# Four fused layers on one core: decays by threes, the whole opening convolution on TensorE, and 1/sqrt as exp(-ln/2)

## The chip, the cores and the metric

The kernel runs on one core of a Trainium2 chip. The metric is device time in microseconds (us) of one launch, lower is better. The engines are named as in the profile: PE (TensorE matmuls; PEld its weight loads), DVE (VectorE), ACT (ScalarE), POOL (GpSimd), SP (SyncE, which issues the DMAs).

## The reference, cut to what matters

Eight images of 192 channels and 48 x 48 positions pass through four layers in float32. Layer 0 is a state-space block: a projection to 384 channels, a 3 x 3 depthwise convolution, a selective scan with 16 states per channel over the 2,304 positions, a layer norm, a gate, a projection and an instance norm.

```python
conv  = depthwise3x3(xin, conv_w) + conv_b
u     = silu(conv)
delta = softplus(dt + dt_proj_b)
h_t   = exp(delta_t * A) * h_(t-1) + delta_t * u_t * B_t     # per channel and state
y_t   = sum over states of h_t * C_t  + u_t * D
out   = (y - mean) * rsqrt(var + EPS) * ln_g + ln_b
out   = (out * silu(z)) @ out_proj, 1x1 fuse, instance norm, + x
```

Layer 1 is a masked depthwise convolution whose taps come from a pooled MLP. Layer 2 is a layer norm, a Fourier mixer (rows and columns DFT, a small gelu MLP on each frequency, inverse) and an MLP. Layer 3 is a layer norm, a sedenion product on 4 x 4 windows, a projection and an MLP. Layers 2 and 3 hold four token layer norms per image.

## The kernel before, in words

**Pieces and steps.** The scan of an image is cut into 6 pieces of 384 positions (TT). A piece has 3 channel blocks of 128 (ND) and 16 states, that is 24 steps (`scan`), each for one block and a pair of states. In a step DVE makes the inputs (L700), runs two hardware scans (L725) and multiplies by C (L705); PE adds the two products into PSUM with two identity matmuls (L763). For ADDED[n] of the 24 steps DVE adds the two products itself (L710) and PE needs one matmul instead of two. The work buffer `hw` is a ring of 3, so the inputs of step n+1 wait until PE has added step n-2. ACT makes the decays exp(delta * A) (L661), two per step, in groups of DG = 2 steps (4 activations) into a ring of 4; a piece begins with AHEAD = 2 steps made at the end of the block before.

**Around the scan.** While piece j is scanned, `finish` completes piece j-1 (mean by PE, variance, rstd, gate z, output projection) and `prepare` makes piece j+1 (input projection L531, convolution, x_proj L552, dt L560, softplus L590 to L596, delta and delta*u L616, L620). In `finish` the rstd is a Sqrt on ACT (L842) followed by a reciprocal on DVE (L822). In `layer_norm` it is the same pair on 96 x 24 values (L1142, L1124). The convolution has 9 taps per channel block; on DVE each tap is one instruction (L610, then 8 of L613), on PE it is a matmul with a diagonal of the tap's weights (L543), followed by a Silu on ACT (L576). `conv_on_pe` puts one of the three blocks on PE.

**Blocks.** The program is a row of blocks; all engines meet at the end of each (L226). The opening has a setup block, a block p0 (scan of piece 0 beside `setup_sedenion`), five blocks j1 to j5, and one called last (scan of the next image's piece 0 beside an instance norm). Then each image has 6 slices (`image`): slice n runs a sixth of layers 1 to 3 of image b beside a scan of a piece of image b+1. Slice 0 holds the masked convolution, the first norm, rows and columns of the DFT and the first frequencies; slice 1 is frequencies alone; slice 2 the inverse, a norm and half an MLP; slice 3 the other half, a norm, the transforms and products; slice 4 the corrections and a projection; slice 5 a norm and an MLP. Images 0 to 5 run all six with scans, image 6 has scans in slices 0 to 4, image 7 has none.

**What sets the order.** Every engine's stream is written out in advance: each stage yields due times between 0 and 1, and `merged` sorts all stages' instructions of a block by them. The tables SHARES, LAG, BEND, SIDE, ADDED and INSTANCE hold these positions. An engine executes its stream strictly in order; a semaphore wait blocks all that stands behind it.

## Time and profile before

| | |
|---|---|
| median of 3 runs | 9012.83 us (9000.92 to 9014.3) |
| the profiled execution | 9010.97 us; span of its instructions 9009.2 us |
| busy, share of the span | DVE 6984.2 us (78%), PE 7012.3 us (78%), ACT 4576.7 us (51%), POOL 1223.4 us (14%) |
| mean granted TensorE clock | 0.846 |
| HBM traffic | 57 GB/s over the span |

A busy share is an average over 56 blocks with different limits. The idle time of an engine before an instruction is put down to what released it; a TensorE clock of 1.00 in a stretch is the full level (2.4 GHz), 0.50 the half (1.2 GHz). A matmul of the program shows as two PE instructions (xcount).

### The profile page before, as it was taken

How to read it: one execution, taken by the hardware profiler on the slowest of the kernel's cores; microseconds unless marked ns; L12 is line 12 of the kernel's file. 1: busy time of each engine (PE TensorE's matmuls, PEld its weight loads, DVE VectorE, ACT ScalarE, POOL GpSimd, SP SyncE). 2: the span in 40 equal slices, each digit the busy share in tenths (PEclk: the TensorE clock that was granted, in tenths of full speed). 3: DMA queues.
4: the chain of work that ended last, by engine and by line, in shares of the span. 5: the costliest groups of instructions: out<-in, count | busy, mean ns of one | idle time of the engine just before them, and what ended most of it. 6: DMA issues, size and time to landing. Idle time of an engine off the chain costs nothing. (4 is left out here: it accounts for less than half of the span.)

```text
span 9009.2 us, 82429 instructions
## 1 busy us (share of the span) xinstructions
PE 7012.3 (78%) x29178; PEld 4209.4 (47%) x29178; DVE 6984.2 (78%) x10404; ACT 4576.7 (51%) x6985; POOL 1223.4 (14%) x1262
## 2 busy tenths in 40 slices
PE   5666777887779878797787877788777987878769
PEld 3232325753347424563256532565335742456258
DVE  6999789887898778978689878987789887894141
ACT  2444575456644565454753656445664456543421
POOL 1222111111111111111111111111111111110000
PEclk7898788887889878898788978888788987889889
DMA  2222222221221222212112222222212121221010
GB/s 73 72 66 70 59 59 62 58 64 52 57 64 50 66 56 58 67 55 70 46 53 67 60 62 60 58 59 63 56 54 69 48 63 56 58 69 42 23 38 16
DMA packets 195307, 517.63 MB, mean 57 GB/s; under 512 B 16142, under 2 KB 75196, under 8 KB 189212
## 3 DMA queue, kind: packets, MB, share of 16 engines
q1 hardware_dynamic: 194876, 512.11, 20.3%
q8 instruction: 244, 4.00, 0.2%
q14 instruction: 187, 1.52, 0.1%
HBM read 434.20 MB, written 77.86 MB: 57 GB/s over the span
## 5 line engine op out<-in xcount | busy, mean ns | idle before, releaser
L725 DVE TENSOR_TENSOR_SCAN scan_work<-decay,state,scan_work 128x384 f32<-128x384 f32 x2304 | 2210.5, 1000 | 3.3
L763 PE MATMUL psum<-scan_work,ident 128*128 128x384 f32 x3056 | 1487.5, 595 | 871.5 <-DVE scan_work L710 581.2
L755 POOL COPY state<-scan_work 128x2 f32<-128x2 f32 x1152 | 1196.1, 1038 | 6729.0 <-DVE scan_work L725 6729.0
L661 ACT ACTIVATE decay<-delta,A 128x384 f32<-128x384 f32 x2304 | 1227.5, 604 | 575.8 <-DVE scan_work L725 421.4
L700 DVE TENSOR_TENSOR scan_work<-delta_u,b_and_c 128x768 f32<-128x768 f32 x1152 | 1091.1, 947 | 496.7 <-PE psum L763 340.7
L763 PEld LDWEIGHTS psum<-scan_work,ident 128*128 128x128 f32 x3056 | 602.4, 221 | 1502.1 <-DVE scan_work L710 755.1
L705 DVE TENSOR_TENSOR scan_work<-scan_work,b_and_c 128x768 f32<-128x768 f32 x1152 | 1098.3, 953 | 32.8
L1666 PE MATMUL psum<-arena 96*96 96x144 f32 x6016 | 790.7, 291 | 117.2 <-PEq L226 117.2
L1666 PEld LDWEIGHTS psum<-arena 96*96 96x96 f32 x6016 | 772.8, 166 | 183.8 <-issue 161.9
L1401 PE MATMUL psum<-arena,fc_tiles 32*128 32x368 f32 (+1 forms) x2400 | 488.6, 664 | 275.8 <-ACT arena L1434 215.6
L1434 ACT ACTIVATE arena<-psum,fc1b 128x1104 f32<-128x1104 f32 (+1 forms) x400 | 473.1, 1183 | 320.0 <-PE psum L1401 317.6
L613 DVE SCALAR_TENSOR_TENSOR u<-conv_in,conv_w,u 128x384 f32<-128x384 f32 x1032 | 597.0, 607 | 0.1
L1250 DVE TENSOR_TENSOR arena<-psum,arena 96x192 f32<-96x192 f32 x384 | 132.8, 346 | 462.0 <-PE psum L1222 460.9
L661 ACT ACT_TABLE_LOAD x352 | 451.6, 1283 | 18.3 <-DVE scan_work L725 9.0
L1209 PE MATMUL psum<-arena,f 96*128 96x384 f32 x1152 | 429.5, 519 | 22.5 <-ACT arena L1240 17.8
L1401 PEld LDWEIGHTS psum<-arena,fc_tiles 32*128 32x128 f32 x2400 | 166.3, 232 | 571.1 <-ACT arena L1434 406.9
L1209 PE MATMUL psum<-arena,m 96*128 96x384 f32 x1152 | 397.8, 494 | 38.2 <-ACT arena L1240 28.7
L1417 PE MATMUL psum<-arena,fc_tiles 128*32 128x368 f32 (+1 forms) x2400 | 412.0, 597 | 19.2 <-ACT arena L1434 19.2
L1222 PE MATMUL psum<-m,arena 128*96 128x192 f32 x2304 | 419.3, 338 | 8.5 <-DVE arena L1250 8.5
L710 DVE TENSOR_TENSOR scan_work<-scan_work 128x384 f32<-128x384 f32 x776 | 419.0, 540 | 3.3 <-issue 1.8
L1222 PEld LDWEIGHTS psum<-m,arena 128*96 128x96 f32 x2304 | 386.7, 170 | 62.3 <-issue 46.0
L1222 PE MATMUL psum<-f,arena 128*96 128x192 f32 x2304 | 401.0, 332 | 2.0 <-DVE arena L1250 1.8
(166 smaller groups left out, 9405.0 us busy)
## 6 DMA issues: line engine op xcount, KB each, us to landing
b_and_c<-bc_scratch SPq DMA_DIRECT2D x384, 768.0 KB, 5.1
arena<-w_hat_scratch SPq DMA_DIRECT2D x8, 2304.0 KB, 12.9
arena<-w_minus_scratch SPq DMA_DIRECT2D x40, 432.0 KB, 4.0
fused_scratch<-gates SPq DMA_DIRECT2D x48, 288.0 KB, 2.9
arena<-fused_scratch SPq DMA_DIRECT2D x8, 1728.0 KB, 12.8
arena<-in_x SPq DMA_DIRECT2D x8, 1728.0 KB, 13.8
spec_in_scratch<-arena SPq DMA_DIRECT2D x48, 288.0 KB, 3.5
arena<-spec_out_scratch SPq DMA_DIRECT2D x16, 864.0 KB, 10.1
```

Of the source, the lines that this page charges most:

```text
L613: nc.vector.scalar_tensor_tensor(acc, src, wt, acc, ALU.mult, ALU.add).then_inc(conv, 1)
L661: nc.scalar.activation(k.a[:, n % DEEP, sub, :], of.delta[:, m, :], ACT.Exp, scale=k.A[:, at:at + 1]).then_inc(sem, 1)
L700: nc.vector.tensor_tensor(k.hw[:, n % 3, :, :], piece.du[:, m, :].unsqueeze(1).to_broadcast([128, 2, TT]), k.bc[:, p % 2, 0, :, :], ALU.mu ...
L705: nc.vector.tensor_tensor(k.hw[:, n % 3, :, :], k.hw[:, n % 3, :, :], k.bc[:, (n // ND) % 2, 1, :, :], ALU.mult).then_inc(product if n in ...
L725: nc.vector.tensor_tensor_scan(k.hw[:, n % 3, sub, :], k.a[:, n % DEEP, sub, :], k.hw[:, n % 3, sub, :], k.state[:, at:at + 1], ALU.mult, ...
L755: nc.gpsimd.tensor_copy(k.state[:, m * NS + 2 * p:m * NS + 2 * p + 2], k.hw[:, n % 3, :, TT - 1]).then_inc(kept, 1)
L763: last = nc.tensor.matmul(piece.acc[m][:, 0:TT], k.t["ident"][:], k.hw[:, n % 3, sub, :], start=p == 0 and sub == 0, stop=p == NS // 2 - 1 ...
L1209: last = nc.tensor.matmul(k.P[:, n % 2, 0:Q], t[w1][:, kc, m * 128:m * 128 + 128], src[:, kc, 4 * (begin + j):4 * (begin + j) + 4, :].rear ...
L1222: last = nc.tensor.matmul(k.P[0:96, 2 + n % 2, 0:C], k.hid[:, j % 2, m, w * 96:w * 96 + 96], t[w2][:, m, :], start=m == 0, stop=m == NF - 1)
L1401: last = nc.tensor.matmul(k.P[:, t, 0:cols], k.W1[32 * t:32 * t + 32, at:at + 128], k.spec[32 * t:32 * t + 32, c0:c0 + cols], start=True, ...
L1434: nc.scalar.activation(k.fh[:, n % 2, :, 0:cols], k.P[:, 0:TILES, 0:cols], ACT.Gelu, bias=k.t["fc1b"][:, 0:1]).then_inc(gel, 1)
L1666: last = nc.tensor.matmul(k.P[0:96, n % 4, q * NW:q * NW + NW], k.wsed[:, kc, i ^ kk, mo * 96:mo * 96 + 96], k.cw[:, kc, i, :], start=m == ...
```

## The change

Six things: (1) decays are made for three steps at a time (DG and AHEAD are 3, the ring holds 6); (2) the rstd of `finish` and of `layer_norm` is a Ln and an Exp with scale -0.5, both on ACT, and the DVE reciprocal is gone (the instance norm keeps its own); (3) from block j1 to the end of the opening `prepare` puts all three channel blocks of the convolution on PE (n_pe = 3), with 18 more diagonals that ACT writes into the arena in p0; (4) in the slices the one block on PE moves from slice 3 to slice 0; (5) ADDED falls from 112 to 89 steps per image; (6) the tables of positions have other numbers.

```diff
+    def conv_diagonal(self, m, tap):
+        if m == ND - 1:
+            return self.conv_diag[:, tap, :]
+        return self.arena[:, (9 * m + tap) * 128:(9 * m + tap) * 128 + 128]
...
+    def scalar(act):
+        for m in range(ND - 1):
+            for tap in range(9):
+                yield .3 + .03 * (9 * m + tap)
+                nc.scalar.activation(k.conv_diagonal(m, tap), k.t["ident"][:], ACT.Copy,
+                                     scale=k.t["conv_w"][:, m * 9 + tap:m * 9 + tap + 1]).then_inc(diagonals, 1)
...
-def prepare(k, piece, work, loaded, conv_on_pe=True, banks_free=None):
+def prepare(k, piece, work, loaded, n_pe=1, banks_free=None):
...
+        for third in range(n_pe):
+            m = n_dve + third
+            for tap in range(9):
+                yield .15 + (.3 if n_pe == 1 else .4) * (third + tap / 9) / n_pe
+                if tap == 0:
+                    pe.wait_ge(copied, m + 1)
+                    bank_free(pe, ND + third)
...
+        for third in range(n_pe):
+            yield .5 if n_pe == 1 else .2 + .4 * (third + 1) / n_pe
+            act.wait_ge(conv_pe, third + 1)
+            nc.scalar.activation(piece.u[:, n_dve + third, :], bank(ND + third)[:, 0:TT], ACT.Silu,
...
-AHEAD = 2
+AHEAD = ND
...
-    DG = 2
+    DG = ND
...
-        yield .45
-        dve.wait_ge(root, 1)
-        nc.vector.reciprocal(rs, rs).then_inc(rstd, 1)
...
-        nc.scalar.activation(rs, bank(VAR)[:, 0:TT], ACT.Sqrt, bias=k.eps[:]).then_inc(root, 1)
+        nc.scalar.activation(rs, bank(VAR)[:, 0:TT], ACT.Ln, bias=k.eps[:]).then_inc(root, 1)
+        act.wait_ge(root, 1)
+        nc.scalar.activation(rs, rs, ACT.Exp, scale=-.5).then_inc(rstd, 1)
...
-        dve.wait_ge(root, 1)
-        nc.vector.reciprocal(k.rs[:], k.rs[:]).then_inc(rinv, 1)
...
-        nc.scalar.activation(k.rs[:], k.rs[:], ACT.Sqrt, bias=k.eps[0:96, :], scale=1.0 / C).then_inc(root, 1)
+        nc.scalar.activation(k.rs[:], k.rs[:], ACT.Ln, bias=k.eps[0:96, :], scale=1.0 / C).then_inc(root, 1)
+        act.wait_ge(root, 1)
+        nc.scalar.activation(k.rs[:], k.rs[:], ACT.Exp, scale=-.5).then_inc(rinv, 1)
...
-          (0.8, 86.1, 4.1),
+          (1.2, 85.3, 4.1),
...
-ADDED = (22, 24, 10, 24, 24, 8)
+ADDED = (19, 11, 11, 16, 24, 8)
...
-CONV_ON_PE = (3,)
+CONV_ON_PE = (0,)
...
-        k.together(*piece_streams(k, work, ps[j], ps[j - 1], (ps[j + 1], 0) if j + 1 < NT else (ps[0], 1)))
-    k.together(*piece_streams(k, work, ps[0], ps[NT - 1], (ps[1], 1)), instance_norm(k, ps[NT - 1], {}))
+        k.together(*piece_streams(k, work, ps[j], ps[j - 1], (ps[j + 1], 0) if j + 1 < NT else (ps[0], 1), n_pe=ND))
+    k.together(*piece_streams(k, work, ps[0], ps[NT - 1], (ps[1], 1), n_pe=ND), instance_norm(k, ps[NT - 1], {}))
...
-        a_all = k.sb("decay", [128, 8 * TT])
+        a_all = k.sb("decay", [128, 12 * TT])
```

The change puts the instructions in another order. Line numbers of the changed kernel lie 11 to 12 higher in `prepare` and `scan`, 9 to 11 higher behind it.

First place: PE in the opening's block j2, from the first convolution matmul. L543 before and L556 now are the diagonal products, L763 and L775 the scan's sums, L552 and L564 x_proj. Before:

```order
L543 MATMUL psum<-conv_in,conv_diagonals 128x384
L763 MATMUL psum<-scan_work,ident 128x384 x2
L543 MATMUL psum<-conv_in,conv_diagonals 128x384 x3
L763 MATMUL psum<-scan_work,ident 128x384 x2
L543 MATMUL psum<-conv_in,conv_diagonals 128x384 x2
L763 MATMUL psum<-scan_work,ident 128x384 x2
L543 MATMUL psum<-conv_in,conv_diagonals 128x384 x2
L763 MATMUL psum<-scan_work,ident 128x384 x2
L543 MATMUL psum<-conv_in,conv_diagonals 128x384
L763 MATMUL psum<-scan_work,ident 128x384 x4
L552 MATMUL psum<-u,w_xp 44x384 x3
```

And now:

```order
L556 MATMUL psum<-conv_in,arena 128x384 x2
L775 MATMUL psum<-scan_work,ident 128x384 x2
L556 MATMUL psum<-conv_in,arena 128x384 x6
L775 MATMUL psum<-scan_work,ident 128x384 x2
L556 MATMUL psum<-conv_in,arena 128x384 x5
L775 MATMUL psum<-scan_work,ident 128x384 x2
L556 MATMUL psum<-conv_in,arena 128x384 x5
L775 MATMUL psum<-scan_work,ident 128x384 x2
L556 MATMUL psum<-conv_in,conv_diagonals 128x384 x5
L775 MATMUL psum<-scan_work,ident 128x384 x2
L556 MATMUL psum<-conv_in,conv_diagonals 128x384 x4
L775 MATMUL psum<-scan_work,ident 128x384 x2
```

Where 9 diagonal products stood between the sums of six steps, 27 now stand, five or six ahead of each pair of sums.

Second place: ACT in the opening's block j2, from the group of decays before the rstd of `finish`. L661 before and L673 now are the decays, L842 and L851 the first half of the rstd, L846 and L857 the Silu of the gate. Before:

```order
L661 ACTIVATE decay<-delta,A 128x384 x4
L842 ACT_TABLE_LOAD
L842 ACTIVATE scan_rstd<-psum,eps 128x384
L846 ACT_TABLE_LOAD
L846 ACTIVATE gates<-psum 128x384 x2
```

And now:

```order
L673 ACTIVATE decay<-delta,A 128x384 x6
L851 ACT_TABLE_LOAD
L851 ACTIVATE scan_rstd<-psum,eps 128x384
L853 ACT_TABLE_LOAD
L853 ACTIVATE scan_rstd<-scan_rstd 128x384
L857 ACT_TABLE_LOAD
L857 ACTIVATE gates<-psum 128x384 x2
```

The Exp stands right behind the Ln, with a table load of its own.

Third place: ACT in slice 1, a stretch in its middle. L1434 before and L1445 now are the gelus of the frequencies. Before:

```order
L661 ACT_TABLE_LOAD
L661 ACTIVATE decay<-delta,A 128x384 x4
L1434 ACT_TABLE_LOAD
L1434 ACTIVATE arena<-psum,fc1b 128x3x368 x3
L1448 ACTIVATE arena<-psum 96x368
L661 ACT_TABLE_LOAD
L661 ACTIVATE decay<-delta,A 128x384 x4
L1434 ACT_TABLE_LOAD
L1434 ACTIVATE arena<-psum,fc1b 128x3x368 x3
```

And now:

```order
L673 ACT_TABLE_LOAD
L673 ACTIVATE decay<-delta,A 128x384 x6
L1445 ACT_TABLE_LOAD
L1445 ACTIVATE arena<-psum,fc1b 128x3x368 x4
L1459 ACTIVATE arena<-psum 96x368
L1445 ACTIVATE arena<-psum,fc1b 128x3x368 x3
```

Seven gelus now follow one another where a group of decays with its two table loads cut them before.

## Rows read from the trace of the kernel before

**Rows 1.** Busy time by stretch: columns named in the first row; x is instructions.
```profile
core 0: us, PE busy (x) PEld busy (x) DVE busy (x) ACT busy (x) POOL busy (x), PEclk, DMA share, GB/s
248.00:793.00 545.00, 355.14 (x870) 164.80 (x870) 536.20 (x645) 260.56 (x420) 127.25 (x128) 0.90 0.21 64
793.00:911.90 118.90, 76.35 (x174) 34.96 (x174) 113.24 (x146) 58.30 (x88) 21.78 (x26) 0.84 0.25 74
```
**Rows 2.** The same view, slices 0 to 5 of image 3.
```profile
4114.20:4326.70 212.50, 153.72 (x476) 66.72 (x476) 147.84 (x226) 108.09 (x169) 28.96 (x28) 0.76 0.23 59
4326.70:4483.30 156.60, 121.47 (x508) 40.66 (x508) 123.47 (x162) 125.16 (x155) 23.64 (x25) 0.82 0.15 47
4483.30:4651.70 168.40, 136.16 (x500) 79.15 (x500) 147.95 (x244) 90.47 (x136) 22.23 (x25) 0.86 0.23 61
4651.70:4836.70 185.00, 127.69 (x518) 85.96 (x518) 173.89 (x241) 84.83 (x148) 31.67 (x26) 0.80 0.24 73
4836.70:4999.00 162.30, 151.93 (x956) 130.03 (x956) 141.32 (x222) 67.08 (x119) 26.37 (x27) 0.97 0.19 55
4999.00:5181.20 182.20, 159.80 (x620) 108.67 (x620) 141.72 (x222) 106.96 (x155) 25.61 (x26) 0.92 0.21 58
```
**Rows 3.** Waits of DVE, blocks j1 to last: us in total, times, longest.
```profile
DVE scan_work L700 <- PEq L226: 13.8, 6, 12.2
```
**Rows 4.** Waits of DVE, slices with scans, images 0 to 6.
```profile
DVE scan_work L700 <- PE psum L763: 340.7, 152, 8.0
DVE arena L1250 <- PE psum L1222: 200.4, 74, 12.7
DVE delta L616 <- ACT delta L596: 146.8, 20, 11.4
```
**Rows 5.** DVE groups of block j2: xcount | busy us, mean ns | idle before.
```profile
L725 DVE TENSOR_TENSOR_SCAN scan_work<-decay,state,scan_work 128x384 f32<-128x384 f32 x48 | 46.1, 1003 | 0.0
L705 DVE TENSOR_TENSOR scan_work<-scan_work,b_and_c 128x768 f32<-128x768 f32 x24 | 23.2, 965 | 1.4
L700 DVE TENSOR_TENSOR scan_work<-delta_u,b_and_c 128x768 f32<-128x768 f32 x24 | 22.6, 940 | 0.3 <-PEq L226 0.3
L613 DVE SCALAR_TENSOR_TENSOR u<-conv_in,conv_w,u 128x384 f32<-128x384 f32 x16 | 9.3, 611 | 0.0
L822 DVE RECIPROCAL scan_rstd<-scan_rstd 128x384 f32<-128x384 f32 x1 | 2.5, 2526 | 0.0
L610 DVE TENSOR_SCALAR u<-conv_in,conv_w,vec 128x384 f32<-128x384 f32 x2 | 1.0, 476 | 0.0
```
**Rows 6.** Timeline of PE, block j2: start us, us, x of PE instructions.
```profile
418.64 2.10 PE L543 MATMUL psum<-conv_in,conv_diagonals 128*128 128x384 f32 x6
422.29 1.56 PE L763 MATMUL psum<-scan_work,ident 128*128 128x384 f32 x4 [1.55 <-DVE scan_work L705]
```
**Rows 7.** Timeline of ACT, block j2, around the Sqrt of `finish`.
```profile
374.66 1.28 ACT L842 ACT_TABLE_LOAD   x1
375.95 0.58 ACT L842 ACTIVATE scan_rstd<-psum,eps 128x384 f32<-128x384 f32 x1
```
**Rows 8.** Groups of the whole span: DVE's additions, diagonals made by ACT, the Ln's table loads.
```profile
L710 DVE TENSOR_TENSOR scan_work<-scan_work 128x384 f32<-128x384 f32 x776 | 419.0, 540 | 3.3 <-issue 1.8
L968 ACT ACTIVATE arena<-ident,tap_weights 96x96 f32<-96x96 f32 x64 | 17.8, 362 | 4.3 <-DVE tap_weights L956 4.3
L596 ACT ACT_TABLE_LOAD x48 | 61.6, 1283 | 0.9
```
**Rows 9.** Timeline of ACT, slice 1: two gelus in a row, then its end.
```profile
4333.10 1.18 ACT L1434 ACTIVATE arena<-psum,fc1b 128x1104 f32<-128x1104 f32 x1 [1.71 <-PE psum L1401]
...
4481.00 2.13 ACT L661 ACTIVATE decay<-delta,A 128x384 f32<-128x384 f32 x4
```
**Rows 10.** Timeline, start of image 7's slice 5: the norm's rstd.
```profile
8897.37 0.31 ACT L1142 ACTIVATE rstd_tok<-rstd_tok,eps 96x24 f32<-96x24 f32 x1
8897.72 0.30 DVE L1124 RECIPROCAL rstd_tok<-rstd_tok 96x24 f32<-96x24 f32 x1 [0.67 <-ACT rstd_tok L1142]
```

More of the change, by code:

```diff
@@ L384, in setup_sedenion @@
     nc, d = k.nc, k.d
-    loaded, w_ready, b_mm, tmp_s, stored, below = k.sems(6)
+    loaded, w_ready, b_mm, tmp_s, stored, below, diagonals = k.sems(7)
     ar = k.arena
@@ L452, in tensor @@
         last.then_inc(b_mm, 1)
-    return dict(sync=sync, vector=vector, tensor=tensor)
+    def scalar(act):
[4 more added lines that the diff above has]
+                                     scale=k.t["conv_w"][:, m * 9 + tap:m * 9 + tap + 1]).then_inc(diagonals, 1)
+    return dict(sync=sync, scalar=scalar, vector=vector, tensor=tensor)
 class Piece:
@@ L482, in prepare @@
     j = piece.j
-    n_dve = ND - 1 if conv_on_pe else ND
+    n_dve = ND - n_pe
     at = 1 if j == 0 else 2
@@ L488, in prepare @@
     off = (row0 - TR * j) * W
-    CONV = ND
-    XP = ND + ND - n_dve
+    XP = ND + n_pe
     DT = XP + 1
-    emptied = ([(copied, m + 1) for m in range(ND)] + [(u_done, 1)] * (ND - n_dve) + [(xp_done, 1)]
+    emptied = ([(copied, m + 1) for m in range(ND)] + [(u_done, n + 1) for n in range(n_pe)] + [(xp_done, 1)]
                + [(soft, 2 * m + 2) for m in range(ND)])
@@ L533, in tensor @@
             last.then_inc(in_mm, 1)
-        for tap in range(9 if conv_on_pe else 0):
-            yield .15 + .3 * tap / 9
-            if tap == 0:
-                pe.wait_ge(copied, ND)
-                bank_free(pe, CONV)
-                if j in (0, NT - 1):
-                    pe.wait_ge(border, 3 if j == 0 else 1)
-            dy, dx = divmod(tap, 3)
-            last = nc.tensor.matmul(bank(CONV)[:, 0:TT].rearrange("p (r c) -> p r c", c=W), k.conv_diag[:, tap, :],
-                                    k.xin[:, ND - 1, dy:dy + TR, dx:dx + W], start=tap == 0, stop=tap == 8)
-            if tap == 8:
-                last.then_inc(conv_pe, 1)
+        for third in range(n_pe):
[5 more added lines that the diff above has]
+                    bank_free(pe, ND + third)
+                    if j in (0, NT - 1):
+                        pe.wait_ge(border, 3 if j == 0 else 1)
+                dy, dx = divmod(tap, 3)
+                last = nc.tensor.matmul(bank(ND + third)[:, 0:TT].rearrange("p (r c) -> p r c", c=W), k.conv_diagonal(m, tap),
+                                        k.xin[:, m, dy:dy + TR, dx:dx + W], start=tap == 0, stop=tap == 8)
+            last.then_inc(conv_pe, 1)
         yield .6
@@ L572, in scalar @@
                                  bank(m)[:, 0:n_tok].rearrange("p (r c) -> p r c", c=W), ACT.Copy).then_inc(copied, 1)
-        if conv_on_pe:
-            yield .5
-            act.wait_ge(conv_pe, 1)
-            nc.scalar.activation(piece.u[:, ND - 1, :], bank(CONV)[:, 0:TT], ACT.Silu,
-                                 bias=v[:, CONV_B, ND - 1:ND]).then_inc(u_done, 1)
+        for third in range(n_pe):
+            yield .5 if n_pe == 1 else .2 + .4 * (third + 1) / n_pe
+            act.wait_ge(conv_pe, third + 1)
+            nc.scalar.activation(piece.u[:, n_dve + third, :], bank(ND + third)[:, 0:TT], ACT.Silu,
+                                 bias=v[:, CONV_B, n_dve + third:n_dve + third + 1]).then_inc(u_done, 1)
         for m in range(n_dve):
@@ L1775, in piece_streams @@
         streams.append(fetch(k, b, piece, loaded))
-        aux.append(prepare(k, piece, work, loaded, conv_on_pe, None if ended is None else (ended.out, 2)))
+        aux.append(prepare(k, piece, work, loaded, n_pe, None if ended is None else (ended.out, 2)))
     if scanned is not None:
```

26 lines of the change are left out of this document (13 added, 13 removed).

## The prediction

> **What bounds the kernel now.** The page's totals (DVE and PE both 78% busy) do not say which engine sets the end, so I first read busy time by stretch. In blocks j1 to j5 DVE is busy 536.20 of 545.00 us, PE 355.14 and ACT 260.56; in the last block DVE 113.24 of 118.90 [rows 1]. The waits of DVE there are 13.8 us in all, nearly one hand-over of 12.2 us [rows 3]. So the opening is bound by DVE, and what leaves DVE there leaves the time until PE or ACT becomes late. The slices are mixed [rows 2]. Slice 3 is DVE's (173.89 of 185.00), slice 4 is PE's (151.93 of 162.30), slices 2 and 5 lie between. Slice 0 is bound by no engine: DVE is idle for 65 of 212.50 us, and a chain of stages runs through all engines. In slice 1 ACT is the busiest (125.16 of 156.60). Over the slices DVE's longest waits are for PE's sums L763 (340.7 us), for the MLP's matmuls L1222 (200.4) and for the softplus L596 (146.8) [rows 4]. Time freed on DVE is therefore time gained in the opening, and a part of it in the slices.
>
> **The opening.** In each of six blocks DVE loses 16 of L613 (9.3 us), 2 of L610 (1.0) and the reciprocal (2.5): 12.8 us [rows 5]. PE gains 18 diagonal products. Three of them took 2.10 us, 0.70 each, so PE gets 12.6 us more: 71 + 13 = 84 us in a block that would shrink to 96 us; by the total it fits. Locally it does not. In the convolution's stretch of the new order 27 products and six pairs of sums (1.56 us each) need 18.9 + 9.4 = 28.3 us [rows 6], while DVE's six steps take 6 x (46.1 + 23.2 + 22.6)/24 = 23.0 us [rows 5]. PE falls 5.3 us behind. The ring of three lets PE lag by about one step (3.8 us) before L700 waits, so between 0 and 5.3 us come back per block; I take 2.5. Second, the softplus at the end now finds another table than its own on ACT, so a load of 1.28 us [rows 7] enters the chain that ends at L616: 0 to 1.28, I take 0.5. The Silus of the three blocks are activations as before; the first two products' Silus cost another pair of loads, on an ACT with half its time free: nothing, while decays stay two groups deep. The rstd: Sqrt 0.58 and reciprocal 2.5 become Ln 0.58, load 1.28, Exp 0.58 [rows 5, 7], a chain 0.6 us shorter, not counted. A block gains 12.8 - 3.0 = 9.8 (6.2 to 12.8); the last one 1.0 less, since it may end with ACT's decays, of which six are now made instead of four. Five times 9.8 and once 8.8: **-58 us** (-77 to -36).
>
> Block p0 gets 18 diagonals on ACT, at most 0.36 us each by the nearest row, a copy of 96 x 96 [rows 8]: 6.5 us on an engine with most of that block free. Their readers come a block later. 0 (up to 3: they stand between decays).
>
> **Table loads.** By the two orders the loads go from 919 to 876: 18 more in the opening, 10 fewer in each image with all its scans (six of them in slice 1), 5 more in image 7. A load takes 1.28 us and the activation behind it begins at once (374.66 + 1.28 = 375.94, the Sqrt at 375.95) [rows 7]: I price a switch at 1.28. The Trainium skill (ScalarE: Activation LUTs, What ACT_TABLE_LOAD costs) puts a switch at about 2.66 us, drain included. By that slice 1 would gain 6 x 1.38 = 8.3 us more and the seven images 58 us more, an estimate from that page; the trace shows no such drain. The same page (Table sets: the hidden batching unit) has ln and exp in one set, so that the new Exp would need no load. The trace speaks against it for this program: the Ln behind the Exp of the softplus has its load 48 times [rows 8], and the new order shows one between Ln and Exp.
>
> **The slices, per image** (DVE freed; what I take; bounds).
> Slice 0: nine convolution instructions (5.2), reciprocals (2.5 + 0.3), three additions L710 (0.54 each, 1.6): 9.6 us off DVE [rows 5, 8, 10]. PE gets nine products and three sums, 9 x 0.70 + 3 x 0.78 = 8.6 us [rows 6], the products mostly where it waits for the DFT's DMA. One group of decays leaves the gelu chain, two loads and 2.13 us, while the gelu behind waits 1.71 us for PE [rows 9]: -3. Taken -3 (-9.6 to +8.6).
> Slice 1: ACT loses six loads and gains an Exp, -7.7 + 0.6 [rows 7]; the block ends with ACT's decays [rows 9], now six, +1.1. Against that, every gelu that now follows a gelu waits up to 1.71 us [rows 9], four such places, 0 to 6.8; and 13 steps no longer added on DVE bring PE 13 x 0.78 = 10.1 us [rows 6], which delay the chain only where ACT waits. -6.0 + 2.5 + 1.5: taken -2 (-6 to +10.9). The 9.5 us that DVE loses are not on this chain.
> Slice 2: DVE 2.5 + 0.3 - 0.5 = 2.3; it is busy 148 of 168 and ends the block: -2 (-5 to +2; both ends for the moved positions).
> Slice 3: DVE loses eight additions (4.3) and 2.8, and takes the convolution back (5.2): -1.9 on the bound engine: -2 (-4 to +3).
> Slice 4: 2.5 off DVE, PE the bound and unchanged: -1 (-2.5 to 0).
> Slice 5: 2.8 off DVE, two loads off ACT, PE's 160 of 182 unchanged: -1.5 (-5 to +1).
> Slices 0 to 4 run seven times with scans, slice 5 six times: 7 x -10 + 6 x -1.5 = **-79 us**.
>
> **Norms without cover.** In image 7 nothing hides that the norm's Exp and its load replace a reciprocal: 1.28 + 0.31 - 0.30 = 1.3 us [rows 7, 10], four norms and image 6's last: **+6 us**. In other slices a step of the scan lies beside it.
>
> **Sum.** -58 - 79 + 6 = -131 on the profiled execution's 9010.97 us (1.9 below the median of the runs): **8880 us**, 1.5% faster. The shape of the sum matters more than its digits: almost half comes from six blocks where I see the bound, the rest from a third of the time that DVE gives up in the slices.
>
> **Rivals.**
> (a) PE becomes the bound in slices 0 and 1: the sums and products added there stand in the way of the chain, at 0.70 to 0.78 us each or twice that where the granted clock is at the half level (its mean is 0.76 and 0.82 there). At the upper bounds, (8.6 + 10.9) x 7 = +137, with slices 2 to 5 as forecast (7 x -5 and -9 = -44), -58 and +6: 9052 us, slower. It decides from about 14 us per image in these two slices together, where it eats the 96 us of the rest. For it: PE's share is 72% and 78% there already. Against: the products sit in the DFT's DMA wait, and the added sums stand behind the second matmul of a frequency, beside a gelu.
> (b) The time of DVE counts in full: opening -77, and per image 9.6 + 9.5 + 2.3 + 1.9 + 2.5 + 2.8 = 28.6, 7 times less one slice 5, -197; +6: 8743 us. For it: DVE ends slices 2 to 5. Against: DVE idles 65 us in slice 0 and 33 in slice 1, waiting for chains that go through ACT.
> (c) The slices gain nothing, since what DVE gives up is waited away before L763 and L1222: -58 + 6, 8959 us. For it: these two are the longest waits [rows 4].
> (d) The opening's convolution does not pay: PE is late from block to block and all 5.3 us, 1.3 us and a clock at the half level come back; with (c) that is within 0.2% of no change, about 8990 us.
>
> **Chances.** Forecast 0.63, (a) 0.06, (b) 0.10, (c) 0.16, (d) 0.05. A measurement of this kernel tells about 0.2% (18 us) from no change: the runs span 13 us. Faster by more: the forecast, (b) and nearly all of (c), 0.88; same: (d) and a rest of (c), 0.06; slower: (a), 0.06. The range takes in (c) and about half of the way to the bounds of the slices (7 x 8 us) below, not (a), (b): 8800 to 8965 us.
>
> **What would show it.** Right: blocks j1 to j5 at 97 to 102 us instead of 109, with DVE still over 90% busy and a new wait of DVE for L763 of some 2 to 3 us each; slice 1 shorter by 0 to 6 us with 26 loads; slice 3 hardly changed; image 7 longer by some 5 us; no reciprocal of 128 x 384. Wrong: if a block of the opening falls to 96 us or less, PE was not late; if it stays above 104, PE or ACT took over. If slices 0 and 1 grow, (a) holds; if slices 2 to 5 fall by more than DVE lost, the moved positions did what no count of instructions shows, and my sum is too small.

## The result, and the profile after

The changed kernel takes 8725.52 us (8724.05 to 8732.88, 3 runs) against 9012.83 before: 0.9687 of the time, 95% interval 0.9665 to 0.9709, 3.1% faster. The forecast was 8880, with a range of 8800 to 8965. The profiled execution took 8732.88 us, span 8731.1, granted clock 0.869.

Busy time by stretch of the changed kernel, as in [rows 1, 2]: blocks j1 to j5, the last block, slices 0 to 5 of image 3.

```profile
core 0: us, PE busy (x) PEld busy (x) DVE busy (x) ACT busy (x) POOL busy (x), PEclk, DMA share, GB/s
248.50:754.30 505.80, 404.73 (x1050) 203.02 (x1050) 480.89 (x550) 283.27 (x440) 97.00 (x128) 0.88 0.23 69
754.30:864.20 109.90, 81.21 (x210) 41.05 (x210) 102.06 (x127) 62.61 (x92) 22.59 (x26) 0.89 0.28 80
3972.10:4169.70 197.60, 151.79 (x500) 67.80 (x500) 139.32 (x212) 107.73 (x171) 23.09 (x28) 0.82 0.24 64
4169.70:4329.30 159.60, 128.37 (x534) 45.88 (x534) 115.40 (x148) 117.58 (x150) 19.36 (x25) 0.82 0.15 46
4329.30:4491.80 162.50, 129.27 (x498) 75.07 (x498) 145.93 (x243) 90.98 (x138) 18.30 (x25) 0.90 0.25 63
4491.80:4673.90 182.10, 126.46 (x516) 86.52 (x516) 172.10 (x240) 85.80 (x150) 28.10 (x26) 0.80 0.26 74
4673.90:4834.80 160.90, 152.15 (x956) 130.51 (x956) 139.21 (x221) 64.13 (x118) 26.12 (x27) 0.96 0.21 55
4834.80:5012.70 177.90, 154.46 (x620) 106.29 (x620) 139.14 (x220) 104.90 (x155) 15.96 (x26) 0.93 0.21 60
```

The same cut over all images (means in us; slices 0 to 3 over images 0 to 6, 4 and 5 over images 0 to 5), with the forecast's difference beside the measured one:

| stretch | before | after | measured, in all | forecast, in all |
|---|---|---|---|---|
| setup and p0 | 248.0 | 248.5 | 0 | 0 |
| j1 to j5, each | 109.0 | 101.2 | -39 | -49 |
| last | 118.9 | 109.9 | -9 | -9 |
| slice 0 | 211.4 | 194.3 | -120 | -21 |
| slice 1 | 158.0 | 158.4 | +3 | -14 |
| slice 2 | 168.0 | 163.1 | -35 | -14 |
| slice 3 | 185.1 | 179.5 | -39 | -14 |
| slice 4 | 162.4 | 161.5 | -7 | -7 |
| slice 5 | 182.7 | 177.6 | -34 | -9 |
| image 7 | 689.9 | 689.8 | 0 | +6 |

(Slices 4 and 5 of image 6, shorter, are counted with theirs.) But for rounding the measured differences add up to the 278 us between the two profiled executions. The opening did nearly what was forecast; slice 0 alone gave 100 us more than its term, and slices 2, 3 and 5 another 70.

Waits of DVE in the slices with scans, the rows that answer to [rows 4] (L712, L1261 and L628 were L700, L1250 and L616):

```profile
DVE scan_work L712 <- PE psum L775: 310.7, 146, 6.7
DVE delta L628 <- ACT delta L608: 159.3, 28, 13.1
DVE arena L1261 <- PE psum L1233: 157.6, 74, 7.3
```

DVE works 244 us less over the span (6984.2 to 6740.0), yet the waits for PE's sums fell as well, 340.7 to 310.7, and those for the MLP's matmuls from 200.4 to 157.6. The forecast had two thirds of the time freed on DVE in the slices turn into waiting; over all slices it did not. In slices 2, 3 and 5 the time fell by 4.9, 5.6 and 5.1 us, where DVE's busy time fell by 2.0, 1.8 and 2.6. Something other than the removed instructions worked there.

Of the opening, first the waits of DVE in blocks j1 to last, which answer to [rows 3]:

```profile
DVE scan_work L712 <- PEq L231: 14.0, 6, 12.4
DVE delta L628 <- ACT delta L608: 11.0, 5, 2.2
DVE scan_y L754 <- PE psum L775: 3.7, 6, 0.7
DVE scan_work L712 <- PE psum L775: 0.5, 2, 0.3
```

The one wait that I expected, of the scan's inputs (L712) for PE's sums (L775), is 0.5 us in six blocks; the other wait for these sums, of `scan_y` (L754), is 3.7, where it was 0.7 before. The new one is for the softplus (L608), 2.2 us in each of five blocks. The 27 diagonal products of block j2 show in two groups, by what holds the diagonals:

```profile
L556 PE MATMUL psum<-conv_in,arena 128*128 128x384 f32 x36 | 12.3, 485 | 0.0
L556 PE MATMUL psum<-conv_in,conv_diagonals 128*128 128x384 f32 x18 | 6.1, 485 | 0.0
```

(12.3 + 6.1)/27 is 0.68 us for one, close to the 0.70 from [rows 6]. The sums behind them were nearly on time all the same.

### The profile page after: what moved, and what is told of

It reads as the page before. It is cut to its first block and busy times, and to the rows that moved or that the text cites. A ratio compares the mean times of both kernels' runs of the same rounds, so it can differ in the third digit from the quotient of the medians.

```text
span 8731.1 us, 83167 instructions
## 1 busy us (share of the span) xinstructions
PE 6947.3 (80%) x29716; PEld 4229.0 (48%) x29716; DVE 6740.0 (77%) x10055; ACT 4539.4 (52%) x7040; POOL 1063.7 (12%) x1262
## 5 line engine op out<-in xcount | busy, mean ns | idle before, releaser
L775 PE MATMUL psum<-scan_work,ident 128*128 128x384 f32 x3378 | 1536.5, 569 | 534.5 <-DVE scan_work L722 320.9
L767 POOL COPY state<-scan_work 128x2 f32<-128x2 f32 x1152 | 1035.2, 899 | 6609.7 <-DVE scan_work L737 6609.7
L712 DVE TENSOR_TENSOR scan_work<-delta_u,b_and_c 128x768 f32<-128x768 f32 x1152 | 1090.9, 947 | 486.0 <-PE psum L775 311.2
L673 ACT ACTIVATE decay<-delta,A 128x384 f32<-128x384 f32 x2304 | 1206.1, 602 | 344.3 <-DVE scan_work L737 213.3
L775 PEld LDWEIGHTS psum<-scan_work,ident 128*128 128x128 f32 x3378 | 666.6, 215 | 1173.6 <-DVE scan_work L722 410.5
L1677 PEld LDWEIGHTS psum<-arena 96*96 96x96 f32 x6016 | 774.4, 167 | 204.6 <-issue 182.0
L1445 ACT ACTIVATE arena<-psum,fc1b 128x1104 f32<-128x1104 f32 (+1 forms) x400 | 472.6, 1181 | 349.9 <-PE psum L1412 348.8
L1412 PE MATMUL psum<-arena,fc_tiles 32*128 32x368 f32 (+1 forms) x2400 | 437.5, 618 | 266.8 <-ACT arena L1445 227.6
L625 DVE SCALAR_TENSOR_TENSOR u<-conv_in,conv_w,u 128x384 f32<-128x384 f32 x936 | 538.5, 606 | 0.1
L1261 DVE TENSOR_TENSOR arena<-psum,arena 96x192 f32<-96x192 f32 x384 | 133.1, 347 | 415.9 <-PE psum L1233 415.5
L1220 PE MATMUL psum<-arena,m 96*128 96x384 f32 x1152 | 402.8, 502 | 26.6 <-ACT arena L1251 15.7
L1412 PEld LDWEIGHTS psum<-arena,fc_tiles 32*128 32x128 f32 x2400 | 147.9, 216 | 544.5 <-ACT arena L1445 412.5
L1233 PE MATMUL psum<-m,arena 128*96 128x192 f32 x2304 | 399.0, 328 | 13.8 <-DVE arena L1261 13.8
L1233 PEld LDWEIGHTS psum<-f,arena 128*96 128x96 f32 x2304 | 375.2, 164 | 31.0 <-issue 19.6
L1553 DVE TENSOR_TENSOR arena<-arena 96x1152 f32<-96x1152 f32 x256 | 332.3, 1349 | 19.5 <-ACT arena L1634 18.2
```

What stands on the lines that cost most here:

```text
L625: nc.vector.scalar_tensor_tensor(acc, src, wt, acc, ALU.mult, ALU.add).then_inc(conv, 1)
L673: nc.scalar.activation(k.a[:, n % DEEP, sub, :], of.delta[:, m, :], ACT.Exp, scale=k.A[:, at:at + 1]).then_inc(sem, 1)
L712: nc.vector.tensor_tensor(k.hw[:, n % 3, :, :], piece.du[:, m, :].unsqueeze(1).to_broadcast([128, 2, TT]), k.bc[:, p % 2, 0, :, :], ALU.mu ...
L767: nc.gpsimd.tensor_copy(k.state[:, m * NS + 2 * p:m * NS + 2 * p + 2], k.hw[:, n % 3, :, TT - 1]).then_inc(kept, 1)
L775: last = nc.tensor.matmul(piece.acc[m][:, 0:TT], k.t["ident"][:], k.hw[:, n % 3, sub, :], start=p == 0 and sub == 0, stop=p == NS // 2 - 1 ...
L1220: last = nc.tensor.matmul(k.P[:, n % 2, 0:Q], t[w1][:, kc, m * 128:m * 128 + 128], src[:, kc, 4 * (begin + j):4 * (begin + j) + 4, :].rear ...
```

## The experiments

Three readings were on the table. **ADD**: each part is worth what it is worth alone, and the parts add. **DVE**: what counts is DVE's freed time, wherever it is freed. **FIT**: the positions are fitted to the other parts; without them the parts gain little or lose, and the positions without the parts gain little too. In the expectations of the next four runs ORDER stands for the forerunner of FIT; in those of the shifted kernels further down it means something else, which is said there.

### One part alone, the rest as before

`rstd_alone` takes the Ln and Exp:

```diff
-        nc.scalar.activation(rs, bank(VAR)[:, 0:TT], ACT.Sqrt, bias=k.eps[:]).then_inc(root, 1)
+        nc.scalar.activation(rs, bank(VAR)[:, 0:TT], ACT.Ln, bias=k.eps[:]).then_inc(root, 1)
+        act.wait_ge(root, 1)
+        nc.scalar.activation(rs, rs, ACT.Exp, scale=-.5).then_inc(rstd, 1)
```

(and the same in `layer_norm`, with both reciprocals gone).

> Edit: only part (2) on the kernel before, Ln and Exp on ACT in place of Sqrt and DVE's reciprocal; order and tables as before. Theory DVE (time freed on DVE counts nearly in full): 48 reciprocals of 2.5 us and 32 of 0.3 us less, -90 to -130 us, with each opening block 2.5 us shorter and each slice 2 to 3 us. Theory ORDER (the gain of the slices lies in the new positions and in what stands between the steps of their chains): the opening gains 2.5 us in each of six blocks, the slices under 1 us each, -15 to -50 us in all.

Measured: 8965.9 us, 0.9947 of before (0.9931 to 0.9964), 47 us gained. Slice 0 became 4.7 us shorter, blocks j1 to j5 2.0 each; image 7 grew by 5.9. The total lies in ORDER's range, but slice 0 gave more than the under 1 us that ORDER had for a slice.

`decays_alone` takes the groups of three:

```diff
-AHEAD = 2
+AHEAD = ND
-    DG = 2
+    DG = ND
```

> Edit: only part (1) on the kernel before, decays for three steps at a time, a ring of 6 and three steps made ahead; tables as before. Theory DVE: DVE loses nothing, so no change, within 20 us. Theory ORDER, in the form that groups of decays cut the gelu chains: slices 0, 1 and 5 lose table loads and breaks, slice 0 shortens by 4 to 8 us in its frequencies, slice 1 by 0 to 5, slice 5 by 2 to 4; -40 to -110 us in all, and the opening unchanged.

Measured: 9192.63 us, 1.0197 (1.018 to 1.0214), 180 us slower. A miss: one reading expected no change, the other a gain. Slice 1 grew from 158.0 to 166.4 us although it has 25 table loads instead of 32 and ACT is busy 116 us instead of 125, and slice 2 from 168.0 to 181.8. Slice 2 of image 3 in this kernel, the largest waits of ACT and DVE:

```profile
ACT arena L1240 <- PE psum L1209: 23.4, 13, 10.5
...
DVE scan_work L700 <- PE psum L763: 21.1, 5, 7.6
```

The same two in slice 2 of the kernel before:

```profile
ACT arena L1240 <- PE psum L1209: 11.6, 13, 2.4
...
DVE scan_work L700 <- PE psum L763: 13.2, 3, 5.8
```

The first had another 7.6 us there, ahead of the gelus' table load, 19.2 against 23.4 in all. ACT waits more though it works less, and DVE with it: DVE's idle time in the slice goes from 20 to 34 us. That six decays in a row now stand ahead of the MLP's gelus, which PE's one stream needs before the next sums, fits this; it is argued, not shown.

`tables_alone` takes SHARES, LAG, BEND, SIDE, INSTANCE (the numbers stand in the diff of `old_positions` below, signs turned) and

```diff
-ADDED = (22, 24, 10, 24, 24, 8)
+ADDED = (19, 11, 11, 16, 24, 8)
-CONV_ON_PE = (3,)
+CONV_ON_PE = (0,)
```

> Edit: only parts (4), (5) and (6) on the kernel before: the new tables of positions, ADDED and the slice that has a convolution block on PE. Theory DVE: 23 additions per image less are 12 us per image, -60 to -90 us, spread over slices 1 and 3, slice 0 gaining the 7 us that DVE gives up there. Theory ORDER: slice 0 shortens by 8 to 15 us, in its pooled part and its norm and rows, where the positions moved; -70 to -150 us in all. If positions fit only with the other parts: no gain or a loss.

Measured: 8977.03 us, 0.9955 (0.9939 to 0.9972), 36 us gained: slice 0 -8.5 us, as ORDER had it, but slice 1 +9.8, so that the total is less than either reading's range.

`opening_alone` takes the diagonals and three blocks on PE:

```diff
-    k.together(*piece_streams(k, work, ps[0], ps[NT - 1], (ps[1], 1)), instance_norm(k, ps[NT - 1], {}))
+    k.together(*piece_streams(k, work, ps[0], ps[NT - 1], (ps[1], 1), n_pe=ND), instance_norm(k, ps[NT - 1], {}))
```

> Edit: only part (3) on the kernel before, the whole convolution of the opening's blocks j1 to last on PE. Both theories: 10.3 us of DVE's time leave each of six blocks, and PE's lag gives some back: blocks at 100 to 104 us instead of 109, -30 to -55 us in all, slices unchanged. If the rest of PE's lag is what the changed kernel's 5 us of DVE idle time per block are, DVE is idle about 5 us per block here too.

Measured: 8976.26 us, 0.9956 (0.994 to 0.9973), 37 us gained. Blocks j1 to j5 take 102.4 us each and the last 110.3, so 41.6 us of gain lie in the opening, as expected; DVE idles 3.9 us a block there, where some 5 were expected. Image 7, whose instructions and positions are those of before, took 6.8 us longer. I come back to that.

The four alone give -47 + 180 - 36 - 37: 60 us slower. Together they give 287 us faster. ADD is wrong by 347 us in the sum, more than the whole gain.

### One part undone, the rest as in the changed kernel

`no_decays`, `no_rstd` (the Sqrt, and the reciprocals on DVE) and `old_positions`, in this order:

```diff
-AHEAD = ND
+AHEAD = 2
-    DG = ND
+    DG = 2
```
```diff
+        nc.vector.reciprocal(rs, rs).then_inc(rstd, 1)
...
+        nc.scalar.activation(rs, bank(VAR)[:, 0:TT], ACT.Sqrt, bias=k.eps[:]).then_inc(root, 1)
```
```diff
-          (1.1, 48.3, 10.6, 7.7, 41.8, 0.9),
+          (2.4, 48.3, 10.6, 13.5, 41.8, 2.3),
...
-LAG = (0.034, 0.006, 0.041, 0.043, 0.088, 0.013)
-BEND = (-0.07, -0.61, 0.29, -0.62, -0.28, 0.34)
-SIDE = ((0, 45, 41.4, 6.5),
+LAG = (0.034, -0.006, 0.044, 0.043, 0.088, 0.008)
+BEND = (-0.02, -0.47, 0.19, -0.32, -0.26, 0.33)
+SIDE = ((2.3, 45, 44.2, 6.5),
...
-INSTANCE = (0.511, 0.662, 0.915)
+INSTANCE = (0.548, 0.692, 0.911)
```

(SHARES is the cut of each slice between its stages, SIDE that of `finish` and `prepare`, LAG shifts DVE's due times of the layers, BEND curves those of the scan.)

> Edit: the changed kernel with part (1) undone, decays for two steps at a time again, all else kept. Theory ADD (the parts add up: groups of three cost 179 us wherever they stand): 8545 to 8600 us, faster than the changed kernel. Theory FIT (the new positions were laid out for groups of three, and only there do they pay): 8780 to 8900 us, slower than the changed kernel, the loss in slices 1, 2 and 5.

> Edit: the changed kernel with part (2) undone, Sqrt on ACT and the reciprocal on DVE again, all else kept. Theory ADD: 47 us slower, 8770 to 8785. Theory FIT: more than that, 8790 to 8880, since reciprocals of 2.5 us fall into positions without room for them. In both the opening's blocks are 2 to 3 us longer.

> Edit: the changed kernel with the old numbers in SHARES, LAG, BEND, SIDE and INSTANCE alone; ADDED and the slice with the convolution on PE stay new. Theory FIT: what the other parts free is waited away or worse, 8950 to 9100 us, about the kernel before or slower, slices 1 and 2 at 165 us and over. Theory DVE (what DVE gives up counts, wherever the rest stands): 8730 to 8800 us.

Measured: `no_decays` 8921.64 us, 0.9907 (0.989 to 0.9923), 196 us above the changed kernel; `no_rstd` 8774.46 us, 0.9738 (0.9721 to 0.9754), 49 above; `old_positions` 9096.04 us, 1.0098 (1.0081 to 1.0115), 371 above and slower than before. The first is 22 us over FIT's range, with its loss in slices 0, 1 and 5 (6 to 7 us each) and little in slice 2 (2.5); the last lies in FIT's range. `no_rstd` has the number that ADD expected, 47, of which 14 lie in the opening (103.5 us a block instead of 101.2). The groups of three that cost 180 us at the old positions gain 196 at the new ones: that is FIT. And the reading DVE falls with `old_positions`, whose slices 1 and 2 of image 3 are these:

```profile
4324.60:4494.50 169.90, 128.50 (x534) 46.40 (x534) 115.22 (x148) 117.70 (x150) 20.69 (x25) 0.82 0.15 44
4494.50:4673.40 178.90, 139.78 (x498) 80.19 (x498) 145.98 (x243) 87.92 (x136) 20.96 (x25) 0.84 0.22 57
```

Same instructions on PE and DVE (ACT has 54 table loads fewer than the changed kernel over the whole run, and gains nothing by it), same busy time of DVE to 0.2 us, and 10.3 and 16.4 us more than in the changed kernel. What differs is who stands ahead of whom. DVE's waits in slice 2, first of `old_positions`:

```profile
DVE scan_work L712 <- PE psum L775: 21.2, 6, 7.9
DVE scan_work L712 <- PEq L231: 6.5, 1, 6.5
DVE scan_y L831 <- PE psum L801: 4.8, 1, 4.8
DVE arena L1261 <- PE psum L1233: 4.2, 1, 4.2
```

and of the changed kernel:

```profile
DVE scan_work L712 <- PE psum L775: 6.4, 4, 2.6
DVE scan_y L831 <- PE psum L801: 6.1, 1, 6.1
DVE scan_work L712 <- PEq L231: 5.2, 1, 5.2
```

The wait of the scan's inputs for PE's sums falls from 21.2 to 6.4 us, 14.8 of the 16.4. In slice 1 of `old_positions` the largest extra is another hand-over, the first convolution instruction waiting for ACT:

```profile
DVE u L622 <- ACT conv_in L583: 15.6, 3, 7.3
```

and in the changed kernel:

```profile
DVE u L622 <- ACT conv_in L583: 6.3, 3, 2.6
```

### Which positions

One table back at a time. `old_counts` has the old ADDED and CONV_ON_PE, `conv_slice_3` CONV_ON_PE alone, `old_side` SIDE alone, `old_shares` SHARES alone.

```diff
-ADDED = (19, 11, 11, 16, 24, 8)
+ADDED = (22, 24, 10, 24, 24, 8)
-CONV_ON_PE = (0,)
+CONV_ON_PE = (3,)
```

> Edit: the changed kernel with the old ADDED (112 instead of 89 steps an image) and the convolution on PE in slice 3 again instead of slice 0; positions and all else new. Theory DVE: DVE has 12 us more per image, so 60 to 90 us slower, slices 1 and 3 by 5 and slice 0 by 5 to 8 us. Theory FIT: slice 0 loses some 5 us and slice 3 gains or loses little, slice 1 unchanged since the gelu chain bounds it; 20 to 60 us slower. If the clock does it: slice 0's mean granted clock falls back from 0.83 to under 0.79.

> Edit: the changed kernel with the old SIDE alone, that is where finish and prepare stand within slices 0, 3 and 5. If SIDE carries what the positions are worth there (5 us in slice 0, 4 in slice 3, 9 in slice 5 by the run with all old positions): 60 to 120 us slower. If BEND and LAG carry it: under 20 us slower. Slices 1, 2 and 4 have the same SIDE and must not change.

> Edit: the changed kernel with the old SHARES alone, the positions of the later layers' stages. If SHARES carry it: slices 0, 1 and 5 lose 5, 11 and 9 us, 120 to 170 us in all. If BEND and LAG, which bend and shift the scan against the rest, carry it: slice 1 loses under 3 us, and all in all under 40 us. Slice 2 has the same SHARES and must not change.

> Edit: the changed kernel with the block of the convolution on PE in slice 3 instead of slice 0, ADDED and positions new. If the convolution's move made slice 0 short: slice 0 at 198 to 201 us instead of 194 and its clock lower, slice 3 4 to 6 us shorter, since DVE bounds it and loses 5.2 us there, so 0 to 20 us slower in all. If ADDED made the loss that the run with the old counts showed in slice 0 (4 us): slice 0 stays at 194, and the whole is faster by 20 to 40 us.

Measured, us above the changed kernel, with the ratio to before: `old_counts` 110 (0.981, 0.9794 to 0.9827), `conv_slice_3` 37 (0.9715, 0.9692 to 0.9738), `old_side` 201 (0.9894, 0.9871 to 0.9916), `old_shares` 190 (0.9883, 0.986 to 0.9906). `old_side` has its loss where its numbers changed: slice 0 back at 210.0 us, so that nearly all of slice 0's gain is gone, slice 3 at 186.1, slice 5 at 184.0. With all positions old slice 0 takes only 199.4, so the tables are fitted to each other as well. `old_shares` loses over half of its 190 us in slice 3 (193.8). Most sizes were missed: `old_side` lost 201 us where 60 to 120 were expected, `old_shares` was expected to lose in slices 0, 1 and 5 (they lost 0.7, 3.0 and 2.6 us each), and `old_counts` and `conv_slice_3` fit neither of their two readings.

But slices moved whose instructions were left alone. In `conv_slice_3` and `old_side` slices 1 and 2 have the same streams as in the changed kernel; slice 2 took 168.1 and 168.3 us instead of 163.1, and slice 1 156.0 and 154.1 instead of 158.4. Slice 1 of image 3 in `old_side`, where the changed kernel has 159.60 us at 0.82:

```profile
4263.40:4417.50 154.10, 121.90 (x534) 43.81 (x534) 115.46 (x148) 117.87 (x150) 20.92 (x25) 0.87 0.16 48
```

Slice 2 moved the same way in a kernel made to beat the changed one, `mixed_rstd`, which puts the reciprocal of `finish` back in slice 1 alone, since `no_rstd` had shown slice 1 at 154.4 us instead of 158.4:

```diff
+        if root_on_dve:
+            yield .45
+            dve.wait_ge(root, 1)
+            nc.vector.reciprocal(rs, rs).then_inc(rstd, 1)
```

> Edit: the changed kernel with Sqrt and reciprocal again in the finish of slice 1 alone, Ln and Exp everywhere else. The run with the reciprocals back had slice 1 at 154.4 us instead of 158.4 and lost the rest elsewhere. Theory (slice 1 is a chain of ACT and PE in which ACT's Exp and its load stand, 1.9 us, and DVE has room there): slice 1 at 154 to 155 us seven times, 20 to 30 us faster, 8695 to 8705 us, faster than both kernels. Rival (the 4 us came from the norms' or the neighbours' state): within 10 us of the changed kernel.

Measured: 8729.81 us, 0.9683 (0.9661 to 0.9705), no difference to the changed kernel, as the rival reading had it. Slice 1 took 153.2 us, 5 less, and slice 2 gave them back (168.4). As `old_side` has slice 1 at 154.1 with no edit to it, the 5 us are not shown to be the reciprocal's.

### Slice 2 started 1 us later

Two readings of that were left: slice 2's time follows from the work that slice 1 hands over, or from when it begins against the granted clock. Eight copies at the end of ACT's stream in slice 1, where ACT is the last to finish, shift slice 2's start and change nothing in it:

```diff
+                for i in range(tail):
+                    self.nc.scalar.activation(self.pause[:, 64 * i:64 * i + 64], self.t["ident"][:, 0:64], ACT.Copy)
```

> The changed kernel with four small copies (128 x 64, some 0.3 to 0.4 us each) added at the end of ACT's stream in slice 1, where ACT ends the slice; nothing else differs, and slice 2's instructions are the same. PHASE (an identical slice 2 takes 163 or 168 us by where the granted clock stands when it begins): slice 2 leaves 162.6 in most images, to 165 or more, with a granted clock under 0.88; then the median is 8726 + 7 x 1.4 + 7 x 3 to 6, 8755 to 8780. ORDER (slice 2's time follows from the work that slice 1 hands over, not from when it begins): slice 2 stays at 162.6 within 1 us, slice 1 grows by 1.2 to 1.6, the median 8734 to 8738.

> The same with eight copies, so that slice 1 is 2.4 to 3.2 us longer than in the changed kernel. PHASE: slice 2 leaves 162.6 here, or in the kernel with four copies, to 165 or more at a granted clock under 0.88. ORDER: slice 2 stays at 162.6 within 1 us, the median is 8743 to 8748.

> The kernel with slice 1's reciprocal back on DVE (slice 2 took 168.4 us in it, in all images), with the same four copies at the end of slice 1. PHASE: slice 2 falls to 163 to 166 in most images, here or with eight copies, at a granted clock of 0.88 or more; the median is then 8730 + 10 - 7 x 3 to 5, 8700 to 8720, below the changed kernel. ORDER: slice 2 stays at 168.4 within 1 us, slice 1 grows by 1.2 to 1.6, the median 8738 to 8742.

> The same with eight copies, slice 1 2.4 to 3.2 us longer. PHASE: slice 2 falls to 163 to 166 here or with four copies, the median 8710 to 8730 where it does. ORDER: slice 2 stays at 168.4 within 1 us, the median 8747 to 8752.

The end of slice 1 in the changed kernel with eight copies; the first decays of slice 2 follow:

```profile
4343.11 3.14 ACT L675 ACTIVATE decay<-delta,A 128x384 f32<-128x384 f32 x6
4346.15 1.26 ACT L249 ACTIVATE pause<-ident 128x64 f32<-128x64 f32 x8
4347.69 2.64 ACT L675 ACTIVATE decay<-delta,A 128x384 f32<-128x384 f32 x5 [0.27 <-PEq L231]
```

The eight add 1.26 us, half of what was expected. Slice 2 behind them, image 3:

```profile
4347.60:4516.50 168.90, 137.84 (x498) 78.63 (x498) 146.13 (x243) 91.04 (x138) 18.34 (x25) 0.85 0.23 61
```

and in `mixed_rstd` without and with the eight, images 3 and 0:

```profile
4323.80:4492.20 168.40, 138.04 (x498) 78.58 (x499) 146.13 (x243) 91.00 (x138) 18.31 (x25) 0.84 0.23 61
```
```profile
1220.50:1383.50 163.00, 129.47 (x498) 75.32 (x499) 145.97 (x243) 91.05 (x139) 20.73 (x25) 0.89 0.24 63
```

| kernel | us | ratio to before | slice 2 over images 0 to 6 | clock there |
|---|---|---|---|---|
| changed | 8725.52 | 0.9687 (0.9665 to 0.9709) | 162.5 to 162.9, once 166.0 | 0.90, once 0.88 |
| with 4 copies | 8746.08 | 0.9703 (0.9684 to 0.9721) | 162.3 three times, 165.5 to 165.8 four | 0.89, 0.87 |
| with 8 copies | 8799.77 | 0.9767 (0.9751 to 0.9784) | 168.0 to 168.9 | 0.85 |
| `mixed_rstd` | 8729.81 | 0.9683 (0.9661 to 0.9705) | 168.4 | 0.84 |
| with 4 copies | 8737.22 | 0.9693 (0.9677 to 0.9709) | 166.7 to 168.0 | 0.84 |
| with 8 copies | 8722.85 | 0.9676 (0.9657 to 0.9695) | 163.0 to 163.2 three times, 166.2 to 166.4 four | 0.89, 0.88 |

A slice of the same 498 PE and 243 DVE instructions takes 162 to 169 us, at granted clocks of 0.90 down to 0.84, by a shift of 1.26 us of its start, and it goes both ways. PE is busy 8.6 us longer on it at the lower clock. That the start decides is shown; that it does so through the clock alone is what these rows suggest, and nothing here separates the clock from all else that hangs on the start. That slice 2's time follows from the work that slice 1 hands over, ORDER in these expectations, is out: it let neither kernel's slice 2 move. The sizes were missed in places: four copies switched the short slice in four images of seven, so that kernel came out 9 us under its range, and left the long one long (166.7). `mixed_rstd` with eight copies is 3 us below the changed kernel, less than either's runs span; nothing here beats it.

Does that explain the positions too? The same eight copies under the old positions and in the kernel before:

> The changed kernel with the positions of before (slice 2 took 178.9 us in it, in all images, 16 more than in the changed kernel), with eight small copies at the end of ACT's stream in slice 1, which move the start of slice 2 by about 1.2 us and change nothing else. If what the positions gain in slice 2 were mostly PHASE, slice 2 would fall to 172 or less here. If it is ORDER with some phase on top, slice 2 moves by 6 us at most, to 173 to 182, and stays at least 7 us above the 162 to 169 that slice 2 has with the new positions; the median is then 9060 to 9130.

> The kernel before with the same eight copies at the end of slice 1. PHASE says that slice 2 (168.0 to 168.3 us in all images but one) moves by 2 us or more in either direction, and that the median moves by more than the 7 x 1.2 = 8 us added, within +-60: 8960 to 9080. If the kernel before had no such sensitivity, slice 2 would stay within 1 us and the median be 9018 to 9026. In neither case does it come near the changed kernel's 8726.

Measured: 9087.62 us (1.0074, 1.0051 to 1.0097) and 9010.46 us (0.9992, 0.9982 to 1.0001). Under the old positions slice 2 goes from 178.9 to 177.9 in all images, still 9 us above the longest that the new positions showed. In the kernel before it takes 167.2 to 169.9, moves of up to 2 us where 2 or more were expected, and the median stays the same within the noise. So of the old positions' 16 us in slice 2 at least 9 are order. The rest, up to 6, can be the start: the granted clock there is 0.84, as in the long slice 2 of the new positions, and one shift alone was tried.

That gives a yardstick. Among the changed kernel, `mixed_rstd` and the four with copies, the means of slices they all share spread without any edit to them: slice 0 193.3 to 195.8, slice 2 163.1 to 168.8, slice 3 177.3 to 182.0, slice 4 160.4 to 163.5; the whole 8723 to 8800 us. It is a lower bound, since only the start of slice 2 was shifted. Against it, `old_positions`, `no_decays`, `old_side` and `old_shares` are losses of order. `conv_slice_3`'s 37 us and `no_rstd`'s 49 lie within it: but for the rstd's 14 us in the opening, these two parts are not shown to gain or lose. `old_counts`' 110 lie a little outside, and much of that is slice 2 again (169.1).

## Why the prediction was wrong, point by point

**The opening: right in size, its parts exchanged.** Forecast 9.8 us a block (6.2 to 12.8), measured 7.9, and 48 in all against 58. DVE's term was 12.8; its busy time fell by (536.20 - 480.89)/5 = 11.1, since instructions on DVE overlap a little in the records (before, their durations add up to 116.4 us a block in 107.2 us of busy time), and summed durations count the overlap. The price in waits was 3.0; DVE's idle time rose from 1.8 to 5.0 us a block, 3.2. The sizes within it were exchanged: PE's lateness, taken at 2.5, cost 0.6 a block (4.2 us in six, 0.7 before), and the softplus behind its new table load, taken at 0.5 of at most 1.28, cost 2.2. For the load alone the bound was right. With decays in groups of two, in `no_decays`, the wait is 1.3 us a block, and blocks j1 to j5 take 99.9 us instead of 101.2 (`opening_alone` shows the same row):

```profile
DVE delta L628 <- ACT delta L608: 6.6, 5, 1.3
```

The other 0.9 us came with the groups of three, for which the sum had no term in blocks j1 to j5.

**Table loads: the price right, the use of it wrong.** A load takes 1.28 us, also between the new Ln and its Exp (block j2, ACT):

```profile
366.29 0.58 ACT L851 ACTIVATE scan_rstd<-psum,eps 128x384 f32<-128x384 f32 x1 [0.34 <-PE psum L808]
366.89 1.28 ACT L853 ACT_TABLE_LOAD   x1
368.18 0.52 ACT L853 ACTIVATE scan_rstd<-scan_rstd 128x384 f32<-128x384 f32 x1
```

The Exp begins 0.01 us behind its load. ACT's busy time in slice 1 fell from 125.16 to 117.58 us, 7.6 where the rows gave 7.1 (six loads less, an Exp more). The Trainium skill (ScalarE: Activation LUTs, What ACT_TABLE_LOAD costs) has about 2.66 us a switch, by an estimate from it 16 us for the six; this trace, with 7.6, does not agree. The slice gained none of it: 158.0 to 158.4. With the decays in groups of two at the new positions it takes 165.6, so groups of three are worth 7 us there, and at the old positions they cost 8. ACT being the busiest engine of slice 1 did not make its busy time the path.

**The slices: the step that failed.** The prediction costed the tables of positions at nothing, "both ends for the moved positions" in slice 2 and bounds of a few us elsewhere, and took about a third of DVE's freed time over the slices. The runs show that the positions decide the sign: 371 us between old and new ones, with the same work on PE and DVE. `old_positions` splits each slice's change in two. With the old positions the rest of the change (the parts, ADDED and the moved convolution block) makes slice 0 12.0 us shorter than before, slices 1 and 2 12.0 and 10.9 longer, slice 3 1.4 shorter, slices 4 and 5 3.6 and 4.3 longer; the new positions then take off 5.1, 11.6, 15.8, 4.2, 4.6 and 9.3. So without them the sum would have been far too good, and slice 0's term was too small even so.

Slice 0 was the term furthest off, -3 forecast and -17.1 measured, twice the 8.5 us that DVE lost there. Parts alone give it -4.7 (rstd), -3.0 (decays) and -8.5 (tables), 16.2 together; the old SIDE takes 15.7 away again. PE was to be busy 8.6 us longer there; in image 3 it was busy 1.9 us less, at a granted clock of 0.82 instead of 0.76. With the old SIDE it is busy 162.78 us, at 0.76 again:

```profile
4050.70:4263.40 212.70, 162.78 (x500) 69.83 (x500) 139.12 (x212) 104.39 (x169) 22.03 (x28) 0.76 0.22 59
```

Whether the clock rose because the chain had fewer gaps or the slice shortened because the clock rose was not tried. The clock is not all of it: in `old_counts` slice 0 of image 3 has 0.76 too, as before, and takes 203.9 us instead of 212.5. Why slice 0 gained as much as it did stays open. Slices 3 and 5 gained 5.6 and 5.1 against 2.0 and 1.5 forecast, and lose 6.6 and 6.4 under the old SIDE. Slice 2's -4.9 is within what a shifted start does, so I claim none of it for the change. My sign that "the moved positions did what no count of instructions shows", slices 2 to 5 falling by more than DVE lost, is what came, in slices 3 and 5 above all; slice 4 fell by 1.0 us, less than DVE's 2.1.

**Image 7: the local price right, the total not measurable.** From the first activation of the rstd to the normalization it now takes longer by 1.2 us, forecast 1.3:

```profile
8618.71 0.32 ACT L1151 ACTIVATE rstd_tok<-rstd_tok,eps 96x24 f32<-96x24 f32 x1
8619.04 1.28 ACT L1153 ACT_TABLE_LOAD   x1
8620.34 0.22 ACT L1153 ACTIVATE rstd_tok<-rstd_tok 96x24 f32<-96x24 f32 x1
8620.59 2.69 DVE L1141 TENSOR_SCALAR arena<-arena,mean_var,rstd_tok 96x192 f32<-96x192 f32 x9 [2.00 <-ACT rstd_tok L1153]
```

1.88 us, where [rows 10] have 0.69 (8897.37 to the reciprocal's end, 8898.02, and the next instruction). But image 7 took 689.9 us before, 686.5 in that kernel with eight copies in slice 1 and 696.7 in `opening_alone`, all three with the same instructions in it. A sum of +6 drowns in that.

**The rivals.** (b), DVE's time in full, came near in number by luck, 8743 us, and is refuted as a mechanism: `old_positions` frees the same time and is slower than before. (a) did not come: slice 0 shrank, with PE's share of it at 77%. (c) is out, as the slices gained 230 us, though with the old positions they lose some 115; (d) is out, as the opening gained 48.
